# Bias of the attention's first five units and its first mask tile loaded in the embedding, into tiles that held raw weights, split weights and x

### Which function is being tuned?

```python
# B = 2, S = 2048, D = 512, 16 heads of 32; bias is (2, 16, 2048, 2048) f32, 512 MB
x = _ln(src) * (1.0 + scale) + shift
q = (x @ Wq + bq).reshape(B, S, N_HEAD, HEAD_DIM).transpose(0, 2, 1, 3)
k = (x @ Wk + bk).reshape(B, S, N_HEAD, HEAD_DIM).transpose(0, 2, 1, 3)
v = (x @ Wv + bv).reshape(B, S, N_HEAD, HEAD_DIM).transpose(0, 2, 1, 3)
scores = jnp.einsum('bhqd,bhkd->bhqk', q / math.sqrt(HEAD_DIM), k)
scores = scores + attention_bias
scores = jnp.where(src_mask, -jnp.inf, scores.astype(jnp.float32))
probs = jax.nn.softmax(scores, axis=-1).astype(v.dtype)
ctx = jnp.einsum('bhqk,bhkd->bhqd', probs, v)
```

### What does the change do?

Five of `attend`'s eight bias tiles and one of its two mask tiles are allocated ahead of all passes. In `constants` and `prepare` the first four serve as the tiles of raw weights and of the split Wo, the fifth as the tile of x. In `prepare`, SyncE's queue loads the bias of units 0 and 1 and the first mask tile ahead of the stores of iteration 5, units 2 and 3 ahead of those of iteration 6, unit 4 ahead of those of the last iteration. `attend` starts with the loads of q and k; the second q stack, the second mask tile and units 5 to 7 follow.

```diff
--- before.py
+++ after.py
@@ -56,6 +56,7 @@
 QB = 256
 NQ = S // QB
 STEPS = B * NHG * NQ
+EARLY = 5
 KT = S // P
 PI = 3.141592653589793
 TWO_PI_A, TWO_PI_B, TWO_PI_C = 6.28125, 0.0019350051879882812, 3.019916050561733e-07
@@ -532,7 +533,7 @@
         q32 = sb("q32", [P, 2, GTOK])
         parts = [sb(f"qk_parts{n}", [P, 2, GTOK], F32R) for n in range(2)]
         v_out = [sb(f"v_out{n}", [P, D]) for n in range(2)]
-        wo_part = [sb(f"wo_part{w}", [P, C, D], F32R) for w in range(2)]
+        wo_part = keep.wo_part
         tp = [k.ps(ctx, f"tp{n}", [P, 512]) for n in range(2)]
         yp = k.ps(ctx, "yp", [P, 512])
         x1p = [k.ps(ctx, f"x1p{n}", [P, D]) for n in range(2)]
@@ -565,7 +566,22 @@
                     sp.wait_ge(v_taken, q * GT + t + 1)
                     sp.dma_start(scr.v[q * GTOK + t * P:q * GTOK + (t + 1) * P, :], v_out[t % 2][:]).then_inc(v_stored[t % 2], 16)
 
+                def load_early(u):
+                    rows = ((u % HG) * S + (u // HG) * P)
+                    sp.dma_start(keep.unit[u][:], i.bias.rearrange("b h q s -> (b h q) s")[rows:rows + P, :]).then_inc(keep.bias_loaded[u], 16)
+
                 for g in range(NG + 1):
+                    if g == 5:
+                        sp.wait_ge(w_low, 4)
+                        load_early(0)
+                        load_early(1)
+                        sp.dma_start(keep.mask0[:], scr.mask[0:P, :]).then_inc(keep.mask0_loaded, 16)
+                    if g == 6:
+                        sp.wait_ge(wo_stored, 32)
+                        load_early(2)
+                        load_early(3)
+                    if g == NG:
+                        load_early(4)
                     for j in range(NQK):
                         if j == 2 and g + 1 < NG:
                             sp.wait_ge(xt_turned, g * GT + GT)
@@ -821,8 +837,8 @@
         kst[1][AHEAD:] = kst[0][AHEAD:]
         qst = [sb(f"q_stack{t}", [P, HG, P], F32R) for t in range(2)]
         vt = sb("v_tile", [P, KT, P])
-        mask = [sb(f"mask{t}", [P, S], BF16) for t in range(2)]
-        unit = [sb(f"unit{u}", [P, S]) for u in range(NU)]
+        mask = [keep.mask0, sb("mask1", [P, S], BF16)]
+        unit = keep.unit + [sb(f"unit{u}", [P, S]) for u in range(EARLY, NU)]
         probs_t = [sb(f"probs_t{t}", [P, HG, KT, P]) for t in range(2)]
         part_max, neg_max = sb("part_max", [P, NU, 2]), sb("neg_max", [P, NU])
         total, inv_total = sb("total", [P, 2, HG]), sb("inv_total", [P, 2, HG])
@@ -832,9 +848,9 @@
         turn_ps = [k.ps(ctx, f"turn_ps{n}", [P, 512]) for n in range(T_BANKS)]
         out_ps = k.ps(ctx, "out_ps", [P, 512])
 
-        bias_loaded = [k.sem(f"at_bias_loaded{u}") for u in range(NU)]
+        bias_loaded = keep.bias_loaded
         q_loaded = [k.sem(f"at_q_loaded{t}") for t in range(2)]
-        m_loaded = [k.sem(f"at_m_loaded{t}") for t in range(2)]
+        m_loaded = [keep.mask0_loaded, k.sem("at_m_loaded1")]
         k_loaded = [k.sem(f"at_k_loaded{h}") for h in range(HG)]
         v_loaded = [k.sem(f"at_v_loaded{c}") for c in range(4)]
         unit_masked, rest_masked, score_ready = k.sem("at_unit_masked"), k.sem("at_rest_masked"), k.sem("at_score_ready")
@@ -905,13 +921,13 @@
                                 sp.wait_ge(rest_masked, s * HG + HG)
                                 load_mask(sp, to_g, to_r, r % 2)
 
-                for r in range(2):
-                    load_q(sp, 0, r, r)
-                    load_mask(sp, 0, r, r)
-                    for h in range(HG):
-                        if r == 0:
-                            load_k(sp, 0, h, 0)
-                        load_bias(sp, 0, r, h)
+                load_q(sp, 0, 0, 0)
+                for h in range(HG):
+                    load_k(sp, 0, h, 0)
+                load_q(sp, 0, 1, 1)
+                load_mask(sp, 0, 1, 1)
+                for u in range(EARLY, NU):
+                    load_bias(sp, 0, u // HG, u % HG)
                 for c in range(4):
                     load_v(sp, 0, c)
                 group(0, 0, True, False)
@@ -1791,6 +1807,12 @@
         keep = Names()
         keep.eye = k.sb(outer, "eye", [P, P])
         keep.eps5 = k.sb(outer, "eps5", [P, 1])
+        span = outer.enter_context(ExitStack())
+        keep.unit = [k.sb(span, f"unit{u}", [P, S]) for u in range(EARLY)]
+        keep.mask0 = k.sb(span, "mask0", [P, S], BF16)
+        keep.bias_loaded = [nc.alloc_semaphore(name=f"bias_loaded{u}") for u in range(2 * HG)]
+        keep.mask0_loaded = nc.alloc_semaphore(name="mask0_loaded")
+        as_rows = lambda u: keep.unit[u][:].rearrange("p (c n) -> p c n", c=C)
         with ExitStack() as front:
             sb = lambda *a: k.sb(front, *a)
             keep.basis = sb("basis", [P, C, 2, R])
@@ -1800,8 +1822,9 @@
             keep.rot = sb("rot", [P, B, P])
             keep.y33 = sb("y33", [R + 1, GTOK])
             keep.bq, keep.bk, keep.bv = sb("bq", [P, C]), sb("bk", [P, C]), sb("bv", [P, D])
-            keep.x_in, keep.x_loaded = sb("x_in", [P, GT, D]), nc.alloc_semaphore(name="x_in_loaded")
-            keep.w_raw = [sb(f"wqkvo_raw{n}", [P, C, D]) for n in range(2)]
+            keep.x_in, keep.x_loaded = as_rows(4), nc.alloc_semaphore(name="x_in_loaded")
+            keep.w_raw = [as_rows(n) for n in range(2)]
+            keep.wo_part = [as_rows(2 + w).bitcast(F32R) for w in range(2)]
             keep.w_raw_loaded = [nc.alloc_semaphore(name=f"wqkvo_raw_in{n}") for n in range(2)]
             keep.w_hi = sb("w_hi", [P, 3, C, D], F32R)
             keep.w_lo = sb("w_lo", [P, 3, C, D], F32R)
@@ -1811,6 +1834,7 @@
             k.pass_done()
         attend(k, i, keep, scr)
         k.pass_done()
+        span.close()
         with ExitStack() as back:
             keep.w1 = [k.sb(back, f"w1_{w}", [P, C, FF], F32R) for w in range(2)]
             keep.w2 = [k.sb(back, f"w2_{w}", [P, FC, D], F32R) for w in range(2)]
```

### Where does the old version spend its time?

One profiled execution on the slowest core, in us unless ns is written; L12 is line 12 of the kernel. 1 busy time (PEld: TensorE's weight loads), 2 busy tenths in 40 slices (PEclk: granted clock), 3 DMA queues, 4 the chain that ended last, 5 costly groups with the idle time before them and its releaser, 6 DMA issues. The chain is left out here.

```text
span 4346.7 us, 100831 instructions
## 1 busy us (share of the span) xinstructions
PE 4134.2 (95%) x36439; PEld 3308.3 (76%) x36439; DVE 2917.2 (67%) x5861; ACT 2167.9 (50%) x3119; POOL 2546.6 (59%) x1027
## 2 busy tenths in 40 slices
PE   7799979999999999999999997789999999999997
PEld 3477758888888888888888885567777778787876
DVE  6465559999999999999999995634444443344333
ACT  5322248888888888888888883211111111111111
POOL 1422159999999999999999995700000053146312
PEclk9999979999999999999999998889999999999999
DMA  8444389999999999999999985620100021012100
GB/s 290 167 174 145 145 299 343 327 342 341 341 342 337 339 332 343 337 326 336 347 341 325 338 321 167 226 59 33 54 29 29 30 84 57 30 54 88 56 29 30
DMA packets 316356, 905.82 MB, mean 208 GB/s; under 512 B 39488, under 2 KB 137808, under 8 KB 246560
## 3 DMA queue, kind: packets, MB, share of 16 engines
q1 hardware_dynamic: 305120, 867.71, 58.4%
q0 software_dynamic: 11072, 36.01, 2.7%
HBM read 792.44 MB, written 111.16 MB: 208 GB/s over the span
## 5 line engine op out<-in xcount | busy, mean ns | idle before, releaser
L935 POOL TENSOR_TENSOR unit<-unit,mask 128x1920 f32<-128x1920 f32 x512 | 1961.6, 3892 | 140.6 <-DMA unit<-in_bias 81.4
L1091 DVE CUSTOM_DVE_ANT_0 unit<-score_ps,unit 128x1024 f32<-128x1024 f32 x1024 | 1246.7, 1217 | 132.5 <-PE score_ps L956 86.5
L1032 ACT ACTIVATE unit<-unit,neg_max 128x2048 f32<-128x2048 f32 x512 | 1027.7, 2007 | 19.3 <-DVE neg_max L1106 19.3
L971 PE MATMUL turn_ps<-eye,unit 128*128 128x128 f32 x8192 | 996.3, 275 | 0.9 <-ACT unit L1032 0.6
L971 PEld LDWEIGHTS turn_ps<-eye,unit 128*128 128x128 f32 x8192 | 910.9, 141 | 104.1 <-DVE probs_t L1113 29.3
L1039 ACT COPY probs_t<-turn_ps 128x512 f32<-128x512 f32 x1280 | 719.0, 584 | 341.7 <-PE turn_ps L971 341.7
L1588 PE MATMUL ff_fp<-ff_ht,w 128*128 128x512 f32 x3072 | 768.6, 399 | 28.4 <-DVE ff_ht L1695 13.3
L1600 PE MATMUL ff_acc<-w,ff_hid 128*128 128x512 f32 x3072 | 758.4, 396 | 1.2 <-DVE ff_hid L1706 1.2
L1588 PEld LDWEIGHTS ff_fp<-ff_ht,w 128*128 128x128 f32 x3072 | 576.7, 189 | 173.7 <-issue 20.8
L1600 PEld LDWEIGHTS ff_acc<-w,ff_hid 128*128 128x128 f32 x3072 | 577.2, 188 | 141.7 <-issue 1.6
L956 PE MATMUL score_ps<-k_stack,q_stack 128*128 128x512 f32 x2048 | 619.9, 424 | 34.9 <-DVE part_max L1091 19.1
(11 more groups left out here) (214 smaller groups left out, 3298.9 us busy)
## 6 DMA issues: line engine op xcount, KB each, us to landing
unit<-in_bias SPq DMA_DIRECT2D x512, 1024.0 KB, 9.7
mask<-mask_dram SPq DMA_DIRECT2D x128, 512.0 KB, 7.8
q_stack<-q_dram SPq DMA_DIRECT2D x512, 64.0 KB, 5.4
k_stack<-k_dram SPq DMA_DIRECT2D x128, 256.0 KB, 8.0
mask_dram<-mask_bf SPq DMA_DIRECT2D x32, 512.0 KB, 3.7
q_dram<-qk_parts SPq DMA_DIRECT2D x32, 512.0 KB, 3.1
k_dram<-qk_parts SPq DMA_DIRECT2D x32, 512.0 KB, 2.8
ff_res<-x_dram SPq DMA_DIRECT2D x16, 1024.0 KB, 5.5
```

Source lines behind the costliest of these rows:

```text
L935: nc.gpsimd.tensor_tensor(unit[u][:, 0:POOLED], unit[u][:, 0:POOLED], mask[r % 2][:, 0:POOLED], ALU.add).then_inc(unit_masked, 1)
L971: last = nc.tensor.transpose(at[:, kk * P:(kk + 1) * P], src[:, keys], keep.eye[:])
L1032: nc.scalar.activation(unit[u][:], unit[u][:], ACT.Exp, bias=neg_max[:, u:u + 1], accum_out=total[:, t, h:h + 1]).then_inc(exp_done, 1)
L1091: nc.vector.tensor_tensor_reduce(out=unit[u][:, cols], in0=score_ps[half][:], in1=unit[u][:, cols], scale=1.0, scalar=LOWEST, op0=ALU.add, ...
```

### How long did it take before?

| what | us |
|---|---|
| median of 3 runs (4337.37 to 4341.9) | 4339.49 |
| the profiled execution's own time | 4348.42 |
| its span in the profile | 4346.7 |
| TensorE busy in the span | 4134.2 |
| VectorE busy | 2917.2 |
| GpSimd busy | 2546.6 |
| ScalarE busy | 2167.9 |

### Did it help?

Run time stayed within half a per cent, down by 0.34%.

| | before | after |
|---|---|---|
| median of 8 runs, us | 4341.55 (4336.07 to 4350.16) | 4324.54 (4318.38 to 4338.07) |
| the profiled execution's own time | 4348.42 | 4324.99 |
| its span | 4346.7 | 4323.3 |
| attention's first load issued | 562.60 | 562.70 |
| GpSimd begins the ninth unit | 620.60 | 605.52 |

The ratio of after to before is 0.9966, 95% interval 0.9952 to 0.9981. Of 4341.55 us that is 14.8 us less, by the interval between 8 and 21; the two medians differ by 17.0 us.

The account below looks back on a forecast made before the run. The prediction took attention's start as bound by its loads, with TensorE's idle time as the nearer bound: 28 - 13.5 = 14.5 us of gain, against 0 to 1 us added in the embedding, giving 4325 us, range 4319 to 4333.

Parts of the forecast that it names:

- What the start saves stays saved.: Attention after its start: TensorE is full in the steady part, so time lost early is not caught up and time saved remains.
- The byte sum: Attention's start: taking out five biases and a mask tile, 5.77 million bytes, is 17 us at 338 GB/s, 22 at 266.
- TensorE sets a nearer bound: 28 - 13.5 = 14.5 us.: Attention up to 660 us: TensorE idles 28 us, 13.5 us of it stay, leaving 14.5 us of gain.
- 7.5 us of idle time for the first k stack: Attention's start: TensorE's first scores wait for the first k stack, so some 7.5 us of its idle time stay.
- slots without v work: Attention's start: the first slots have no v work yet, estimated as 6 us more of TensorE idle time that stays.
- near 603 us: Attention's start: GpSimd, able to mask four units at once, should reach the ninth unit near 603 us, before at 620.60.
- near 570: Attention's start: with no mask tile ahead of it, the first k stack should come near 570 us instead of 573.43.
- The cost of the early loads in the embedding: Embedding: up to 2.5 MB ahead of its stores, about 9 us of transfer, one store some 5 us late; costs 0 to 1 us.

### Why the forecast of 4325 us came out, and which of its steps did not hold

**The main cause.** The changed kernel is faster by 17.0 us in the medians (4324.54 instead of 4341.55 us) and by 14.8 us in the ratio (interval 8 to 21), because 5.5 MB of loads left the attention's start, a stretch in which the DMA engines are full and the other engines wait for them. GpSimd's masking of the ninth unit moved from 58.00 to 42.82 us after the pass begins, 15.2 us. Nearly all of that is won over the first four units: before, each waited for its bias and its masking behind its k stack, and VectorE's additions came 7.5 us apart; after, they come as fast as the k stacks land, 4.75 us apart, and the fourth is 14.9 us earlier. With the same bytes moved a second time at their old places, the ninth unit was back at 59.14 us and the kernel at 0.9996 of the one before (interval 0.9982 to 1.0011), although the early tiles were full and the first four units were masked at once. With 2.5 of the 5.5 MB early the gain at the ninth unit was 7.0 us, in proportion.

**"What the start saves stays saved."** It held where it can be read exactly. VectorE begins each unit's addition 15.0 us sooner in the trace after than before, from unit 8, which is the ninth as they are counted from 0 (624.74 and 609.68 us), to unit 80 (910.69 and 895.68), at 3.97 us a unit in both. Later the two profiles part for other reasons: from unit 8 to the last unit the trace before takes 2001.2 us and the one after 2005.7, 4.5 us more. The stalls of the trace after lie mostly around unit 100, where TensorE's clock was granted at half for 6.8 us from 982 us on. Traces of five variants of the changed kernel take 1996 to 2013 us for the same units. The passes behind the attention took 1703.5 us before and 1690.7 after with the same instructions, 1692 to 1705 in the variants. So the 23.4 us between the two profiled spans is 15.2 us of effect and some 8 us of scatter, and the 2 us between 15.2 and the medians' 17.0 are inside the interval.

**The byte sum (17 us at 338 GB/s, 22 us at 266 GB/s) was too big** against the 15.2 us of the trace, though its 17 us lie inside the interval of the times. It divided the bytes taken out by a mean rate of the stretch. The stretch mixes two kinds: k stacks, in transfers of 32 partitions and 256 KB, move at 194 to 238 GB/s, biases, in transfers of 128 partitions and 1 MB, at 380 to 443 GB/s, with the DMA engines shown full for both. The change took out only the fast kind: 5.77 million bytes in 15.2 us are 380 GB/s. What was left has a lower mean, 267 GB/s. The Trainium skill, page "SBUF — State Buffer", section "Door 1: The DMA port swizzle", has a rule that bears on this: 32 or 64 neighbouring partitions reach only 8 of the 16 ports, with an asymptote of about 218 GB/s against 436 for 128 partitions. The trace agrees with that factor of two, with a k stack of 1.05 million bytes every 4.75 us, 221 GB/s; single slices go above the page's figures, to 238 and 443 GB/s. That the partitions and not the size of the transfers make the difference is not shown, as no run loads k with 128 partitions. Taking the quarters of a k stack in the order 0, 2, 1, 3 was meant to let two transfers use different halves; the rate stayed at 216 to 238 GB/s, with a k stack every 4.46 us instead of 4.75, so a different order of transfers does not undo it.

**"TensorE sets a nearer bound: 28 - 13.5 = 14.5 us."** The number is close to 15.2 and the reasoning is not; that it came out is luck. It took 7.5 us of idle time for the first k stack and 6 for slots without v work as what must stay, and the rest as gain. In the same count, up to 660 us, the idle time went from 28.0 to 17.8 us: 10.2 saved, not 14.5. The first k stack left 9.7 us of idle time and not 7.5, and what came behind it 8.1 us and not 6.

Up to VectorE's addition of unit 8 TensorE's idle time went from 27.5 us (62.14 less 34.67 busy) to 17.7 us (46.98 less 29.27), 9.8 us less. The other 5.4 us by which this stretch is shorter are busy time: nearly the same matmuls (212 and 205 in the records) took 34.67 us at a mean granted clock of 0.64 before and 29.27 us at 0.71 after. TensorE is granted half of its clock, 1.2 of 2.4 GHz, for 30.7 us up to 594 and again from 598 to 611 us before, for 23.9 us up to 587 and again from 597 to 600 us after. This is a count of one stretch and not a second cause. With the masks held back until each k stack had landed, the granted clock was 0.75 and TensorE busy for only 27.98 us, and the addition of unit 8 still came 1.2 us later than with the change.

Nor was TensorE's own work what held the first units: of the 17.7 idle us that stay, 15.1 are waiting for k stacks (9.7 for the first, 2.7 for each of the next two), which land 4.75 us apart. From the fourth unit on the start is already near TensorE's pace: five units take 21.9 us before and 21.7 after, where the steady pace of 3.97 us makes 19.8.

**GpSimd at the ninth unit "near 603 us"** was 605.52, and the first k stack "near 570" let TensorE begin at 572.44. The 603 us came without a sum, so no step can be named for the 2.5 us. For the first k stack, taking the mask tile out ahead of it was priced at some 3.4 us and gave 1.0 (573.43 to 572.44 us). That GpSimd masks four units ahead of k was right and worth little: with the masks held back until each k stack had landed, the ninth unit was masked 0.5 us later and added by VectorE 1.2 us later. And its wait of 10.8 us for the second mask tile was no gate: VectorE stood only 1.00 us for the fifth unit's masking, and with that tile loaded behind the first k stack the wait moved to the next bias and the next mask tile, and the ninth unit came at 43.36 us instead of 42.82.

**The cost of the early loads in the embedding, forecast at 0 to 1 us,** held: VectorE waited for a store tile twice, 9.1 us together, TensorE did not (busy for all of 300 to 540 us in both), and from an x store ahead of the first early load to the attention's first load it was 193.71 us before and 193.51 after. The kernel with these bytes moved twice, the early loads included, took 4342.73 us beside 4346.74 for the one before.

### What carries over to other kernels?

At a pass boundary look for the stretch in which the DMA share is full and the compute engines idle; each load that can go ahead of it into a stretch with idle DMA time was worth its own transfer time here. That holds as long as a later stretch is paced by an engine and cannot make up for it. Price the bytes at the rate of the transfers that leave, read slice by slice, not at the mean of the stretch. A long wait for one tile in a full queue can tell only where that tile stands in the queue; here, moving the tile forward moved the wait.

### What did the runs show of the hardware that was not expected?

- The DMA engines' busy share does not tell the rate: it was full at 194 to 238 GB/s with transfers of 32 partitions and full at up to 443 GB/s with 128.
- With less waiting between the first matmuls TensorE was back at its full clock sooner, at 587 us instead of 594, and behind a second stretch at half clock at 600 us instead of 611. No run shows that the clock itself gave any of the 15.2 us, and that the shorter waits brought it back is the order of events in the traces, not an experiment.
- In the steady attention a unit takes 3.97 us in every trace, with stalls on top: from unit 8 to the last unit it is 1996 to 2013 us in seven traces. Several of the stalls come one or two row blocks behind a load of the next k stacks. With the quarters reordered the one trace had the shortest time, but with one trace for each kernel it stays open whether the order did that.
